# Edge loop of a graph attention layer: running sums rescaled and added to by VectorE in four fused operations

## The chip, the cores and the metric

The kernel runs on one core of a Trainium2 chip. The metric is the device time of one execution in microseconds; lower is better. A core has TensorE (matrix multiplies), VectorE (DVE), ScalarE (ACT), GpSimd (POOL) and SyncE (SP), each with an instruction queue of its own, and they wait for each other by semaphores.

## The reference, cut to what matters

One graph attention layer is followed by a mixture of experts. Only the first part touches the change:

```python
h = (x @ W).reshape(N, HEADS, HEAD_DIM)              # N = 6250, HEADS = 4, HEAD_DIM = 64
e = leaky_relu(alpha_s[src] + alpha_d[dst], 0.2)     # 200000 edges, sorted by dst, and a loop edge per node
m = segment_max(e, dst)
ex = exp(e - m[dst])
alpha = ex / (segment_sum(ex, dst) + 1e-16)
out = segment_sum(h[src] * alpha[:, :, None], dst)
x = x + out.reshape(N, 256) + bias
```

After it comes a layer norm, a router that picks 2 of 6 experts for each node, and three dense layers per expert.

## The kernel before

**Phases.** First the node rows h (with their attention terms) are computed and written to DRAM as node_rows, 260 numbers a node: 4 heads of 65, of which the 65th is a sum of weights. Then the edge loop runs, from about 124 to 2118 us of the trace. Then come the routing and the experts.

**The edge loop.** Nodes lie in 49 windows of 128, one window's nodes on the 128 partitions. Edges lie in 196 groups of 1024, 8 tiles of 128. A step handles one group for one window; a group that spans two windows takes two steps, so there are 244 steps. GpSimd (L700) fetches, with 8 indirect transfers a group, the node rows of the edges' sources into one of 4 slots (raw). SyncE relays: it tells GpSimd that a slot is free (L603), and ScalarE that a group has landed (L606).

**A step** goes through the engines in this order. ScalarE copies the scores out of the landed rows (L857); TensorE turns them (L1144); VectorE runs a scan that gives a maximum per segment (L1441); TensorE turns it back (L1104) and picks it up per node (L1108). VectorE forms the new maximum of the window, and how much it rose (L1485 to L1500). ScalarE makes of the rise a factor keep = exp(-rise) (L873, L875). TensorE looks the maximum up for each edge (L1137); VectorE and ScalarE make weights (L1449 to L1468, L890); VectorE multiplies the rows by them in four parts (L1474), and TensorE adds them up per node, by one-hot matrices, into a PSUM bank, 128 x 260 (L1096).

**The running sums.** acc holds 260 numbers a node for all windows. Two steps behind, ScalarE multiplies the four heads of the step's window by keep, each head with its own factor, one number per partition (L886, four instructions of 65 columns), and signals scaled. Then VectorE adds the PSUM bank (L1509, one instruction of 260 columns) and signals added. ScalarE waits for the last added before it rescales again, since a window often stays the same from step to step.

**The order.** Each engine's order is the order of the code: act_iter, pe_iter and dve_iter each hold one step's instructions, among them those of the steps before and after (on(-1), on(-2), on(1)). The loop body is six such steps (UNROLL), so the seam of the loop comes every sixth step. Which window a step has, and which slot, is data: each engine's queue reads these numbers from a list in SBUF (window_of L1413, slot_of L1416 on VectorE; L866, L852, L853 on ScalarE), and computes addresses with register operations. In the trace these are rows of the queue: TENSOR_LOAD, FUSED_REGOPS, SEQ_ASSERT on DVEq and ACTq. In VectorE's program the two reads for a step stand just behind the addition of the step before, and the scan just behind them.

The wait ahead of the addition and the addition itself:

```python
dve.wait_ge(scaled, k - 1)
dve.wait_ge(agg_ps, k - 1)
dve.nop(nofuse=True)
dve.tensor_tensor(acc_w, acc_w, bank[6 + u % 2][:, 0:ROW], ALU.add).then_inc(added, 1)
```

## Time and profile before

| | us |
|---|---|
| median of 3 runs | 2666.5 (2664.07 to 2668.49) |
| the profiled execution, whole | 2663.5 |
| its span, first to last instruction | 2661.7 |
| edge loop's gathers, first to last start | 124.2 to 2093.1 |
| mean granted TensorE clock over the span | 0.896 |

Busy time is the time in which an engine's data path works. A view of one line shows how often it ran, with shortest, median and longest duration in ns, when it first and last started, and until what its engine sat idle before it. Rows with DVEq or ACTq are the queue's own work, and are not counted as busy. An idle time is put down to the one who came last by the semaphores, and a queue that is busy with its own work does not show there. A granted clock of 1.00 is TensorE's level of 2.4 GHz, 0.50 that of 1.2 GHz; a mean between them is a mixture in time.

### The profile page before, as it was taken

The page shows a single profiled execution, that of the slowest core. Times are in us where ns is not written, and L with a number is a line of the kernel's source. Part 1 is how long each engine was busy: PE and PEld are TensorE (multiplying, and loading weights), DVE is VectorE, ACT ScalarE, POOL GpSimd, SP SyncE. Part 2 cuts the span into 40 slices and gives each one's busy share as a digit, 9 for nine tenths or more (in the row PEclk, how much of TensorE's full clock was granted, in tenths as well). Part 3 has the DMA queues.
Part 4 walks back from the last instruction along what each step waited for, and adds up shares of the span by engine and source line. Part 5 has one row for each costly group of instructions (what it writes and reads, how often), then busy time and mean ns, then how long its engine had stood idle before and what let it go on. Part 6 is the DMA issues. An engine that isn't in the chain of part 4 may idle for free. (4 is left out here: it accounts for less than half of the span.)

```text
span 2661.7 us, 63889 instructions
## 1 busy us (share of the span) xinstructions
PE 2078.2 (78%) x16788; PEld 1581.2 (59%) x16789; DVE 1693.9 (64%) x5500; ACT 1014.3 (38%) x3113; POOL 1781.5 (67%) x1823
## 2 busy tenths in 40 slices
PE   5547777778778787888888888888888756888795
PEld 4435555556555565666666666666666535767675
DVE  5545556566666676667777777778777754554422
ACT  3422323333333333333333434444444344555342
POOL 1167777777777777777777777777777335665654
PEclk9868888888888898989899999999999967999898
DMA  4574434443444344443444444443344334555454
GB/s 157 176 190 110 110 108 108 109 108 109 108 109 109 108 108 108 109 109 108 108 109 109 108 108 109 109 109 108 109 109 110 93 118 114 115 106 106 106 83 60
DMA packets 163807, 297.37 MB, mean 112 GB/s; under 512 B 40897, under 2 KB 102559, under 8 KB 163681
## 3 DMA queue, kind: packets, MB, share of 16 engines
q0 software_dynamic: 96384, 238.58, 35.6%
q1 hardware_dynamic: 55616, 53.73, 6.9%
q10 hardware_dynamic: 11712, 4.01, 0.6%
q8 instruction: 33, 0.54, 0.1%
q14 instruction: 62, 0.50, 0.1%
HBM read 250.36 MB, written 47.42 MB: 112 GB/s over the span
## 5 line engine op out<-in xcount | busy, mean ns | idle before, releaser
L700 POOL DMA_INDIRECT arena<-node_rows,column_data x1568 | 1482.4, 945 | 574.3 <-issue 476.1
L1096 PE MATMUL bank<-arena 128*128 128x260 f32 x3904 | 1054.0, 417 | 1.0 <-DVE arena L1474 1.0
L1096 PEld LDWEIGHTS bank<-arena 128*128 128x128 f32 x3904 | 781.6, 209 | 201.7 <-DVE arena L1474 84.1
L1474 DVE SCALAR_TENSOR_TENSOR arena<-bank,arena 128x512 f32<-128x512 f32 x976 | 663.4, 682 | 0.4 <-issue 0.4
L1441 DVE TENSOR_TENSOR_SCAN scan_ring<-flag_ring,bank 32x128 f32<-32x128 f32 x244 | 99.5, 408 | 469.6 <-PE bank L1144 462.8
L1429 DVE TENSOR_TENSOR arena<-bank,col_ring 128x512 f32<-128x512 f32 x488 | 325.8, 668 | 17.0 <-ACT col_ring L844 17.0
L893 ACT ACTIVATE arena<-bank 128x1024 bf16<-128x1024 bf16 x244 | 249.7, 1023 | 221.8 <-PE bank L1118 221.8
L886 ACT ACTIVATE acc<-acc,keep x976 | 260.6, 338 | 186.7 <-DVE acc L1509 120.4
L857 ACT ACTIVATE score_ring<-arena 128x32 f32 x244 | 63.0, 258 | 585.5 <-SPq L606 478.1
L1118 PE MATMUL bank<-ident_b,arena 128*128 128x128 bf16 x1952 | 211.2, 237 | 88.3 <-DVE arena L1429 84.9
L760 POOL DMA_INDIRECT out_dram<-arena x108 | 172.2, 1594 | 140.3 <-DMA out_dram<-arena 67.6
L1216 PE MATMUL bank<-arena,column_data 128*128 128x256 f32 x864 | 216.1, 408 | 0.0
L1137 PEld LDWEIGHTS bank<-parts,arena 128*128 128x128 bf16 x5856 | 183.2, 96 | 37.7 <-issue 1.0
L1118 PEld LDWEIGHTS bank<-ident_b,arena 128*128 128x128 bf16 x1952 | 123.3, 104 | 134.1 <-DVE arena L1429 102.9
L1144 PE MATMUL bank<-ident,score_ring 128*32 128x128 f32 x244 | 68.9, 282 | 167.5 <-ACT score_ring L857 167.3
L1216 PEld LDWEIGHTS bank<-arena,column_data 128*128 128x128 f32 x864 | 175.1, 208 | 25.5
L1137 PE MATMUL bank<-parts,arena 128*128 x5856 | 182.9, 166 | 0.8 <-issue 0.8
L741 POOL DMA_INDIRECT slot_rows<-arena x98 | 105.6, 1078 | 101.0 <-DVE arena L1620 73.0
L1126 PE MATMUL bank<-ident_b 128*128 128x512 bf16 x488 | 172.0, 439 | 0.0
L1108 PE MATMUL bank<-seg_ring,arena 128*128 128x4 bf16 x1952 | 86.8, 166 | 100.8 <-DVE seg_ring L1453 100.8
L1108 PEld LDWEIGHTS bank<-seg_ring,arena 128*128 128x128 bf16 x1952 | 66.2, 98 | 127.4 <-DVE seg_ring L1453 127.4
L890 ACT ACTIVATE bank<-zexp 128x32 f32<-128x32 f32 x244 | 48.8, 200 | 226.0 <-DVE zexp L1461 224.3
(249 smaller groups left out, 2017.6 us busy)
## 6 DMA issues: line engine op xcount, KB each, us to landing
arena<-node_rows,column_data POOLq DMA_INDIRECT x1568
arena<-slot_rows SPq DMA_DIRECT2D x54, 258.0 KB, 2.9
node_rows<-acc SPq DMA_DIRECT2D x7, 910.0 KB, 10.5
arena<-in_x SPq DMA_DIRECT2D x7, 768.0 KB, 4.7
column_data<-in_x SPq DMA_DIRECT2D x7, 768.0 KB, 5.2
out_dram<-acc SPq DMA_DIRECT2D x7, 768.0 KB
ew<-in_L_ffn_expert_w SPq DMA_DIRECT2D x18, 256.0 KB
flag_rows<-ew SPq DMA_DIRECT2D x8, 512.0 KB, 8.4
```

Source lines behind the costliest of these rows:

```text
L700: pool.indirect_dma_start(raw(g % SLOTS)[:, j * ROW:(j + 1) * ROW], None, node_rows, bass.IndirectOffsetOnAxis(ap=idx_tab[:, g * TILES + j ...
L760: pool.indirect_dma_start(out, bass.IndirectOffsetOnAxis(ap=name_of[j % 4][:, s:s + 1], axis=0), og[j % 2][:, s * DIM:(s + 1) * DIM], None ...
L886: last = act.activation(part, part, ACT.Copy, scale=keep[:, r * HEADS + h:r * HEADS + h + 1])
L893: act.activation(onehot_t(u + 1), bank[(u + 1) % 2][:, :].bitcast(bf16), ACT.Copy).then_inc(oht_set, 1)
L1096: last = pe.matmul(bank[6 + v % 2][:, 0:ROW], onehot32(v)[:, j * P:(j + 1) * P], weighted(v)[:, j * ROW:(j + 1) * ROW], start=(j == 0), st ...
L1108: last = pe.matmul(bank[3][:, 64 + j * HEADS:64 + (j + 1) * HEADS], onehot(u, j), seg_ring[:, u % 2 * Q + j * HEADS:u % 2 * Q + (j + 1) * ...
L1118: last = pe.transpose(bank[(u + 1) % 2][:, :].bitcast(bf16)[:, j * P:(j + 1) * P], onehot(u + 1, j), ident_b[:, :])
L1126: pe.matmul(bank[6 + v % 2][:, 0:512], ident_b[:, :], ident_b[:, :].unsqueeze(1).to_broadcast([P, 4, P]), start=True, stop=True)
L1137: last = pe.matmul(bank[2][:, 256 + j * 8:256 + j * 8 + 8], onehot_t(u)[:, j * P:(j + 1) * P], parts3[:, bass.ds(w * 24 + part * 8, 8)], s ...
L1216: last = pe.matmul(to_bank[:, m * TT:(m + 1) * TT], w[j % 2][:, kk * 256 + m * P:kk * 256 + (m + 1) * P], frm[j % 2][:, kk * TT:(kk + 1) * ...
L1429: dve.tensor_tensor(onehot32(u + 1)[:, part * half * P:(part + 1) * half * P].rearrange("p (j n) -> p j n", n=P), iota_ps.unsqueeze(1).to_ ...
L1474: dve.scalar_tensor_tensor(parts[:, q, 0:HEAD_DIM], weight[:, q, :].to_broadcast([P, 2 * HEADS, HEAD_DIM]), CAP, rows[:, q, 0:HEAD_DIM], A ...
```

## The change

VectorE does the rescaling and the addition together: for each head one scalar_tensor_tensor, acc = acc x keep + PSUM, on 65 columns. ScalarE's four rescalings, its read of the window number for them and the semaphore scaled are gone. keep gets three slots in place of two, as it is read later than it was. In place of scaled and agg_ps VectorE waits for keep_set, agg_ps and the last added.

```diff
-        keep = sb("keep", 2 * HEADS)
+        keep = sb("keep", 3 * HEADS)
@@ act_iter
-                    act.activation(keep[:, (1 - r) * HEADS:(2 - r) * HEADS], rise_up[:, :], ACT.Exp, scale=-1.0).then_inc(keep_set, 1)
-                if on(-2):
-
-                    u2 = (u - 2) % UNROLL
-                    w = window_of(it + (u - 2) // UNROLL, u2)
-                    act.wait_ge(keep_set, k - 1)
-                    if on(-3):
-                        act.wait_ge(added, k - 2)
-                    act.nop(nofuse=True)
-                    for h in range(HEADS):
-                        part = acc[:, bass.ds(w * ROW + h * HC, HC)]
-                        last = act.activation(part, part, ACT.Copy, scale=keep[:, r * HEADS + h:r * HEADS + h + 1])
-                    last.then_inc(scaled, 1)
+                    act.activation(keep[:, (u - 1) % 3 * HEADS:((u - 1) % 3 + 1) * HEADS], rise_up[:, :], ACT.Exp, scale=-1.0).then_inc(keep_set, 1)
@@ dve_iter
-                    acc_w = acc[:, bass.ds(w2 * ROW, ROW)]
-                    dve.wait_ge(scaled, k - 1)
+                    dve.wait_ge(keep_set, k - 1)
                     dve.wait_ge(agg_ps, k - 1)
+                    if on(-3):
+                        dve.wait_ge(added, k - 2)
                     dve.nop(nofuse=True)
-                    dve.tensor_tensor(acc_w, acc_w, bank[6 + u % 2][:, 0:ROW], ALU.add).then_inc(added, 1)
+                    for h in range(HEADS):
+                        part = acc[:, bass.ds(w2 * ROW + h * HC, HC)]
+                        last = dve.scalar_tensor_tensor(part, part, keep[:, (u - 2) % 3 * HEADS + h:(u - 2) % 3 * HEADS + h + 1],
+                                                        bank[6 + u % 2][:, h * HC:(h + 1) * HC], ALU.mult, ALU.add)
+                    last.then_inc(added, 1)
```

VectorE's program, from the addition of a step (L1509) through the reads of window and slot number to the scan of the next step (L1441), before. ISA is a register operation of the queue.

```order
L1509 ISA
L1509 TENSOR_TENSOR acc<-acc,bank 128x260
L1413 TENSOR_LOAD lists
L1413 ISA x2
L1416 TENSOR_LOAD lists
L1416 ISA x2
L1441 SCALAR_TENSOR_TENSOR scan_ring<-flag_ring,bank 32x128
```

The same place after the change. Lines of the edge loop have numbers lower by 12 (L1401 and L1404 are the old L1413 and L1416, the scan is L1429), and the line of the addition is now L1500:

```order
L1500 ISA
L1500 SCALAR_TENSOR_TENSOR acc<-acc,keep,bank 128x65
L1500 ISA
L1500 SCALAR_TENSOR_TENSOR acc<-acc,keep,bank 128x65
L1500 ISA
L1500 SCALAR_TENSOR_TENSOR acc<-acc,keep,bank 128x65
L1500 ISA
L1500 SCALAR_TENSOR_TENSOR acc<-acc,keep,bank 128x65
L1401 TENSOR_LOAD lists
L1401 ISA x2
L1404 TENSOR_LOAD lists
L1404 ISA x2
```

Three register operations and three engine instructions more stand ahead of the two reads, and the scan comes right behind them as before.

ScalarE's program, between the score copy (L857) and the exponential (L890), before:

```order
L873 ACTIVATE rise_up<-rise 128x4
L875 ACTIVATE keep<-rise_up 128x4
L866 TENSOR_LOAD lists
L866 ISA x2
L886 ISA
L886 ACTIVATE acc<-acc,keep 128x65
L886 ISA
L886 ACTIVATE acc<-acc,keep 128x65
L886 ISA
L886 ACTIVATE acc<-acc,keep 128x65
L886 ISA
L886 ACTIVATE acc<-acc,keep 128x65
```

And after, from the score copy on, where the exponential is L878:

```order
L857 ACTIVATE score_ring<-arena 128x32
L873 ACTIVATE rise_up<-rise 128x4
L875 ACTIVATE keep<-rise_up 128x4
L878 ACTIVATE bank<-zexp 128x32
L881 ACTIVATE arena<-bank 128x1024
```

The read of the window number (L866) and four pairs of register operation and rescaling are gone; the rest keeps its order.

## Rows read from the trace of the kernel before

**Rows 1.** The page, part 1: busy time of each engine.

```profile
PE 2078.2 (78%) x16788; PEld 1581.2 (59%) x16789; DVE 1693.9 (64%) x5500; ACT 1014.3 (38%) x3113; POOL 1781.5 (67%) x1823
```

**Rows 2.** The gathers' line L700, whole trace.

```profile
L700 POOL DMA_INDIRECT arena<-node_rows,column_data x1568: 940/946/961, 124.2 to 2093.1; - x196
...
  issue: 476.1, 1563
...
  SPq L603: 11.3, 4
```

**Rows 3.** Who waited for whom: engine, line waited for, total us, times, longest.

```profile
ACT score_ring L857 <- SPq L606: 478.1, 126, 6.1
```

**Rows 4.** Lines L1441 (scan) and L857 (score copy), 1440 to 2110 us.

```profile
L1441 DVE TENSOR_TENSOR_SCAN scan_ring<-flag_ring,bank x93: 407/408/409, 1446.6 to 2105.8; 32x128 f32<-32x128 f32 x93
...
  PE bank L1144: 105.7, 91
...
  PE bank L1144: 10.6, 7
```

**Rows 5.** Busy time by stretch: from:to, length, each engine, granted clock, DMA.

```profile
1446.60:2105.80 659.20, 570.56 (x5522) 427.72 (x5521) 513.71 (x1657) 274.76 (x922) 489.74 (x518) 0.97 0.41 110
2008.18:2016.47 8.29, 6.91 (x58) 5.26 (x59) 5.63 (x19) 3.08 (x11) 6.44 (x7) 0.79 0.42 114
1873.78:1915.54 41.76, 35.85 (x362) 26.89 (x360) 33.45 (x109) 17.83 (x62) 31.40 (x35) 1.00 0.40 109
```

**Rows 6.** Timeline of one step's end: start, length, engine, line, idle before.

```profile
1878.46 0.26 ACT L857 ACTIVATE score_ring<-arena 128x32 f32 x1 [0.93 <-issue]
...
1879.74 0.42 DVE L1509 TENSOR_TENSOR acc<-acc,bank 128x260 f32 x1 [0.30 <-issue]
...
1880.01 0.27 PE L1144 MATMUL bank<-ident,score_ring 128*32 128x128 f32 x1
...
1881.26 0.41 DVE L1441 TENSOR_TENSOR_SCAN scan_ring<-flag_ring,bank 32x128 f32<-32x128 f32 x1 [1.10 <-PE bank L1144]
```

**Rows 7.** Timeline: the next two scans, and row sums at half clock.

```profile
1888.58 0.41 DVE L1441 TENSOR_TENSOR_SCAN scan_ring<-flag_ring,bank 32x128 f32<-32x128 f32 x1 [1.10 <-PE bank L1144]
...
1895.20 0.41 DVE L1441 TENSOR_TENSOR_SCAN scan_ring<-flag_ring,bank 32x128 f32<-32x128 f32 x1 [0.73 <-PE bank L1144]
...
2011.07 4.58 PE L1096 MATMUL bank<-arena 128*128 128x260 f32 x12
```

**Rows 8.** VectorE's queue at 1879.55, 1879.63, 1879.76, 1879.8 to 1881.1, 1881.14.

```profile
L1508 DVEq EVENT_SEMAPHORE  x1: 50/50/50, 1879.6 to 1879.6; - x1
...
L1509 DVEq FUSED_REGOPS  x1: 57/57/57, 1879.6 to 1879.6; - x1
...
L1413 DVEq FUSED_REGOPS  x1: 53/53/53, 1879.8 to 1879.8; - x1
...
L1413 DVEq TENSOR_LOAD <-lists x1: 300/300/300, 1879.9 to 1879.9; - x1
L1413 DVEq FUSED_REGOPS  x1: 190/190/190, 1880.2 to 1880.2; - x1
...
L1416 DVEq SEQ_ASSERT  x1: 23/23/23, 1881.1 to 1881.1; - x1
```

**Rows 9.** Timeline of a step whose rows had come late.

```profile
1217.07 1.07 ACT L886 ACTIVATE acc<-acc,keep  x4 [0.59 <-ACT keep L875]
1218.16 0.20 ACT L890 ACTIVATE bank<-zexp 128x32 f32<-128x32 f32 x1
...
1217.94 0.19 DVE L1461 TENSOR_TENSOR zexp<-zlr,bank 128x32 f32<-128x32 f32 x1
```

**Rows 10.** Groups of instructions: busy us, mean ns, idle before, releaser.

```profile
L886 ACT ACTIVATE acc<-acc,keep x976 | 260.6, 338 | 186.7 <-DVE acc L1509 120.4 <-ACT keep L875 62.8 <-issue 3.5
...
L1459 DVE SCALAR_TENSOR_TENSOR zlr<-zsum 128x32 f32<-128x32 f32 x244 | 46.8, 192 | 0.0
...
L1742 DVE SCALAR_TENSOR_TENSOR arena<-bank,arena,waug 128x256 f32<-128x256 f32 x54 | 23.6, 479 | 73.0 <-PE bank L1257 67.5 <-DMA out_dram<-arena 5.5
```

More of the change, by code:

```diff
@@ L509, in gnn_moe_program @@
          scores_set, top_set, tope_set, lr_set, newmax_set, rise_set, rise_cut, keep_set, ex_ps, zsum_set, zlr_set,
-         z_set, wexp_set, w_set, msg_set, agg_ps, scaled, added) = (
+         z_set, wexp_set, w_set, msg_set, agg_ps, added) = (
             sem(n) for n in ("cols_set onehot_set oht_ps oht_set score_ps scanned scan_ps seg_set px_ps "
                              "scores_set top_set tope_set lr_set newmax_set rise_set rise_cut keep_set "
-                             "ex_ps zsum_set zlr_set z_set wexp_set w_set msg_set agg_ps scaled added").split())
+                             "ex_ps zsum_set zlr_set z_set wexp_set w_set msg_set agg_ps added").split())
         p3_stats, p3_var, p3_std, p3_rstd, p3_yn, p3_yt_ps, p3_yt, p3_rh_ps, p3_rh, p3_lg_ps = (
```

## The prediction

> **What bounds the kernel now.** I read the page's first part, then who waits for whom, then the edge loop stage by stage, because the change touches only that loop. The page shows no full engine [rows 1]. The loop has 244 steps over 196 groups of 1024 edges. GpSimd fetches the rows of a group with 8 indirect transfers, 1568 in all, each 945 ns, and nearly all of its idle time before them is its own issue, 476 us; for a free slot it waited 11 us in four places [rows 2]. One transfer every 1.25 us makes 10.0 us a group, from 124.2 to 2093.1. So through most of the loop the gathers set the pace and the other engines wait: ScalarE waited 478 us for rows that had not landed [rows 3].
>
> That doesn't hold to the end. Edges are sorted by destination and the later windows of 128 nodes hold fewer, so a late group touches more windows and needs more steps. In the stretch from 1446.6 to 2105.8 there are 93 scans, so 92 steps in 659.2 us, 7.17 us each; at 10.0 us a group that is 1.4 steps a group, where the mean of the loop is 244 / 196 = 1.24. TensorE waited for the row scores in 7 of them only, 10.6 us together [rows 4]. Six steps in a row without a half-clock stretch and without such a wait took 41.8 us, 6.96 us each, at a granted clock of 1.00 [rows 4, 5]. The mean clock of the stretch, 0.97, means some 40 us at the lower level. One such step took 8.29 us at 0.79, where the step in the same place of the loop took 7.32 [rows 5 to 7]; in it a run of twelve row sums took 4.58 us [rows 7]. At 3.4 us of half clock a step that is about 12 steps, 0.97 us dearer each. The stretch thus adds up: 92 x 6.96 = 640, plus 12 x 0.97 = 12, plus 7 left for late rows. From 1447 on it is the step, not the gather, that sets the time.
>
> **What sets a step.** VectorE idles 105.7 us before its scan, in 91 steps, put down to TensorE's score transpose (L1144) [rows 4]. That looks like room for more VectorE work, and it is not. In the step of rows 6 the transpose was done at 1880.28, the running-sum addition ended at 1880.16, and the scan began at 1881.26. Between them VectorE's queue was reading two numbers from SBUF (L1413 and L1416), 300 ns and 190 ns and a check each, and its last check was still at work at 1881.14 [rows 8]. The queue reaches the wait before the scan only then. In this step it was last by 0.9 us. The step after the next took 6.62 us, from the scan at 1888.58 to the one at 1895.20, with 0.73 us idle before it [rows 7]; there the transpose and the queue come in at about the same time, so there too more work in the queue is time.
>
> **The change part by part.** (1) Removed on ScalarE: four rescalings a step, 976 in all and 261 us of busy time [rows 10], one read of the window number, and the wait for the last addition. ScalarE is not late in the stretch that counts: its score copy starts 1.5 us before the transpose that needs it [rows 6]. Where rows come late it does these things before the exponential: the four rescalings until 1218.14, the exponential at 1218.16, with its input ready at 1218.13 [rows 9]. So even there it gives back about 0.03 us, and the gathers hide that. I cost it at nothing; in the late stretch the most it could be is the same few hundredths in 92 steps, 3 us.
>
> (2) Added on VectorE's data path: four fused operations of 65 columns in place of one addition of 260 (0.42 us) [rows 6]. No row has this form. From below: a fused operation on 32 columns takes 192 ns; from above: one with a scalar of its own per partition and a PSUM operand takes 479 ns on 256 columns [rows 10]. By its 65 columns it is near the lower one; I take 240 ns. Neighbours overlap by some 0.08 us, so four end 0.3 us later than the one did, and the queue needs 1.0 us more for its reads after that: hidden. The Trainium skill, "VectorE: DVE Perf Modes", section on the TRN2 errata, speaks against splitting: each instruction pays a fixed cost, with 120 + columns cycles for PSUM sources. By it the old addition is 396 ns (the trace has some 420) and four of 65 are 771 ns, 0.38 us more a step; it would be paid only if the data path were what comes last.
>
> (3) Added in VectorE's queue: three more pairs of register operation and issue, and one more wait, since three semaphores replace two. This lands on the path. A pair costs 0.13 us: the register operation of L1509 began at 1879.63 and the next one, behind the issue, at 1879.76; the wait before it began at 1879.55, 0.08 us ahead [rows 8]. Together 3 x 0.13 + 0.07 = **0.46 us a step**. Bounds: 0.08 a pair (the 57 ns of the register operation and a gap) and 0.05 for the wait give 0.3; 0.17 a pair and 0.09 give 0.6. I take 0.46, since its rows are this very place.
>
> (4) The new wait on the last addition and the wait on the factor (keep_set) are for things a step old; they hold nothing up. Nor does the third slot of keep.
>
> **The sum.** After the change a full-clock step takes 6.96 + 0.46 = 7.42 us: 92 x 7.42 = 683. The 12 half-clock steps were waiting for TensorE, which hides the 0.46, so each adds 0.97 - 0.46 = 0.51: 6 us. The 7 us for late rows are gone, because the step is now slower than the gather. That makes 689 against 659: +29.5. The last two additions stand alone at the end and cost +0.5 together; while the step catches up with the gathers at the start of the stretch about 1 us is absorbed. **+29 us.** The slower steps hold the slots longer, so GpSimd should now wait some 25 us for slots, but that wait is the same delay, not a second one. The later phases only shift. The profiled execution took 2663.5 us, 3.0 below the median of the runs shown: 2692.5 in its own terms, **2695.5** at the median of 2666.5. With 0.3 a step: 92 x 7.26 + 12 x 0.67 = 676, +17. With 0.6: 92 x 7.56 + 12 x 0.37 = 700, +41.
>
> **The rivals.** *Hidden, no change.* The 1.1 us idle before the scan takes all of it: either the queue issues the extra operations while it reads from SBUF, or those reads end early enough anyway. For it: the idle time is there in every step. Against: in rows 8 nothing else of the queue begins between two parts of a read, and the scan starts within 0.1 us of the last check. It decides wherever the transpose is later than the queue by 0.46 us, as in the half-clock steps. It gives 2666.5 to 2668. The Trainium skill, "Advanced Engine Details and Errata", section Sequencer Loop, says that other engine instructions can be read and queued while a control instruction executes; by it this rival would win. I give it 8%, as the trace does not bear it out in this place.
>
> *The data path binds.* If a fused operation of 65 columns costs nearly what L1742 costs for 256, 0.48 us, spaced 0.40, four end 1.68 us after the first began. In the step of rows 6 that is 1881.4, while the queue is through at 1881.6. In the step that ends with the scan at 1895.20 the addition began 1.15 us before it (0.42 busy, 0.73 idle), so four would end 0.53 us after the old scan time and the queue 0.46 us after it: the data path decides from about 0.46 us an operation. At 0.55 us each, more than any row of that kind, it is 0.35 us a step more, 92 x 0.35 = 32: 2728. Against it is the 192 ns row. 7%.
>
> *ScalarE's relief shows.* Faster by up to the 3 us of (1) and nothing lands on VectorE: 2663. 2%, since it needs the first rival as well.
>
> **How the numbers follow.** Forecast 83%, hidden 8%, data path 7%, relief 2%. A measurement of this kernel tells about 0.2%, 5 us. Faster 0.02, same 0.09, slower 0.89: a hundredth of the forecast is left to small values. The bounds of 0.3 and 0.6 give 2683 and 2707. TensorE waits a little longer in each step, so the number of half-clock stretches may rise as in earlier, slacker parts of the loop; six more at 0.51 are 3 us. I widen the range by that above, and by 7 below for a cost partly hidden where the transpose is last: 2676 to 2711.
>
> **What would show it.** The new line L1500 with 976 operations of about 0.24 us; six undisturbed steps at 44.5 us; scans of the stretch starting right after the last check of L1404; GpSimd's waits for a slot up from 11 to some 35 us and its last gather near 2115; the last addition near 2147; POOL and DVE after it unchanged but shifted; ScalarE 261 us less busy. A scan that starts at the old spacing in spite of four operations would make the first rival right; operations of 0.45 us or more the second. A step rate that changed before 1400 too would refute the picture of a loop that the gathers pace.

## The result and the profile after

| | before | changed |
|---|---|---|
| median | 2665.3 us (2661.6 to 2668.5) | 2700.7 us (2697.3 to 2702.6) |
| ratio | | 1.0133, 95% interval 1.012 to 1.0146 |
| profiled execution, whole | 2663.5 us | 2702.6 us |

The change costs 35.4 us between the medians and 39.1 us between the two profiled executions. Line numbers have moved: the scan is L1429 now, the transpose of the scores L1132, the reads L1401 and L1404, the additions L1500. The page, part 1, of the changed kernel, against [rows 1]:

```profile
PE 2083.9 (77%) x16788; PEld 1583.4 (59%) x16789; DVE 1798.9 (67%) x6232; ACT 755.0 (28%) x2137; POOL 1782.2 (66%) x1823
```

ScalarE is 259 us less busy and VectorE 105 us more; neither says where 39 us come from. The new operations, from the groups of instructions (busy us, mean ns of one, idle before):

```profile
L1500 DVE SCALAR_TENSOR_TENSOR acc<-acc,keep,bank 128x65 f32 x976 | 207.9, 276 | 35.9 <-issue 31.0 <-ACT keep L875 3.4 <-PE bank L1084 1.5
```

They take 276 ns each. One step's end, from the timeline, the place of [rows 6]:

```profile
1962.13 0.85 DVE L1500 SCALAR_TENSOR_TENSOR acc<-acc,keep,bank 128x65 f32 x4
...
1962.89 0.27 PE L1132 MATMUL bank<-ident,score_ring 128*32 128x128 f32 x1
...
1963.74 0.41 DVE L1429 TENSOR_TENSOR_SCAN scan_ring<-flag_ring,bank 32x128 f32<-32x128 f32 x1 [0.76 <-PE bank L1132]
```

The four additions are over at 1962.98, the transpose at 1963.16, and the scan begins at 1963.74. VectorE's queue between them, against [rows 8], gives the first and last of the rows of each line:

```profile
L1500 DVEq FUSED_REGOPS  x4: 57/57/57, 1961.7 to 1962.1; - x4
...
L1401 DVEq TENSOR_LOAD <-lists x1: 300/300/300, 1962.3 to 1962.3; - x1
...
L1404 DVEq SEQ_ASSERT  x1: 23/23/23, 1963.6 to 1963.6; - x1
```

The four register operations of L1500 begin at 1961.72, 1961.85, 1961.99 and 1962.12 (0.13 to 0.14 apart); the first read's load at 1962.33; the last check of L1404 begins at 1963.60, takes 23 ns, and the scan follows some 0.1 us after its end. The queue is the last to come, and the scan begins 0.58 us after the transpose. This is the scan of u3 in the table below. In the kernel before, full-clock steps in that place have the scan 0.11 us after the transpose (median), with queue and transpose coming in together; in the places of [rows 6] and of the scan after it, u1 and u2, it was 1.0 and 0.8 us, and is 1.4 now.

The stretches of the trace (columns as in [rows 5]), changed kernel first, then two that were not shown of the kernel before. Steps 134 to 151 lie in the second row, the last 92 steps in the third:

```profile
400.00:800.00 400.00, 311.83 (x2698) 231.73 (x2695) 270.03 (x941) 85.71 (x270) 302.59 (x320) 0.88 0.40 108
1322.54:1450.75 128.21, 107.41 (x1018) 80.43 (x1019) 102.29 (x357) 32.43 (x102) 96.89 (x103) 0.95 0.40 108
1450.75:2143.01 692.26, 581.72 (x5523) 434.28 (x5522) 553.42 (x1932) 175.93 (x551) 487.31 (x516) 0.95 0.39 104
```

```profile
400.00:800.00 400.00, 313.53 (x2701) 231.85 (x2700) 251.73 (x811) 133.51 (x451) 302.53 (x321) 0.87 0.40 108
1320.17:1446.61 126.44, 106.16 (x1022) 79.40 (x1021) 94.88 (x307) 49.53 (x166) 95.48 (x101) 0.96 0.40 109
```

Up to 800 us the gathers pace both kernels, 302.6 and 302.5 us of GpSimd in 400 us. The last 92 steps take 692.3 us against 659.2 [rows 5], 33.1 more. The line of the gathers, against [rows 2], and the lines of the scan and the score copy from 1440 us on, against [rows 4]:

```profile
L700 POOL DMA_INDIRECT arena<-node_rows,column_data x1568: 940/946/962, 124.5 to 2127.7; - x196
...
  issue: 471.3, 1547
...
  SPq L603: 50.4, 20
```

```profile
L1429 DVE TENSOR_TENSOR_SCAN scan_ring<-flag_ring,bank x94: 407/408/409, 1442.6 to 2143.0; 32x128 f32<-32x128 f32 x94
...
  PE bank L1132: 60.2, 61
  issue: 36.7, 33
...
  SPq L606: 6.3, 5
```

The last gather is 34.6 us later. GpSimd waits 50.4 us for slots, in 20 places, where it was 11.3 in 4.

A table for the rest of the text. It is worked out from the starts of the scans of the last 92 steps: the median time from one scan to the next, by place in the loop body of six, over steps with no half-clock stretch. "Sum" adds the six medians. A dash means that no step of the loop body had a full clock in that place; every pass of the changed kernel and of the two-fused one had a half-clock stretch in it, so the 44.6 was put together from different passes and not measured in one.

| kernel | u0 | u1 | u2 | u3 | u4 | u5 | sum | 92 steps |
|---|---|---|---|---|---|---|---|---|
| before | 7.11 | 7.48 | 7.32 | 6.61 | 6.63 | 6.61 | 41.8 | 659 |
| changed | 7.56 | 7.89 | 7.94 | 7.08 | 7.08 | 7.09 | 44.6 | 692 |
| changed, reads ahead | 7.57 | 6.78 | 6.66 | 6.60 | 6.60 | 6.60 | 40.8 | 653 |
| before, queue only | 7.39 | - | 7.86 | 6.92 | 6.91 | 7.06 | - | 681 |
| before, data path only | 7.11 | 7.49 | 7.32 | 6.62 | 6.64 | 6.62 | 41.8 | 660 |
| one fused | 7.19 | 7.51 | 7.39 | 6.69 | 6.70 | 6.69 | 42.2 | 662 |
| two fused | 11.12 | - | 7.54 | 7.19 | 6.82 | 6.84 | - | 728 |
| two fused, shifted | 7.31 | 7.63 | 7.57 | 6.83 | 6.83 | 6.97 | 43.1 | 676 |
| before, reads ahead | 7.12 | 6.60 | 6.60 | 6.60 | 6.60 | 6.60 | 40.1 | 653 |
| before, all reads ahead | 7.11 | 6.98 | 6.79 | 6.60 | 6.60 | 6.60 | 40.7 | 653 |
| changed, all reads ahead | 7.56 | 6.87 | 6.93 | 6.60 | 6.60 | 6.60 | 41.2 | 654 |

u0 is the place behind the loop's seam; u1 and u2 end the steps in which the addition needs a window read of its own.

### The profile page after: what moved, and what is told of

Read it like the earlier page. It is cut to its first block and busy times, and to the rows that moved or that the text cites. A ratio compares the mean times of both kernels' runs of the same rounds, so it can differ in the third digit from the quotient of the medians.

```text
span 2700.6 us, 62446 instructions
## 1 busy us (share of the span) xinstructions
PE 2083.9 (77%) x16788; PEld 1583.4 (59%) x16789; DVE 1798.9 (67%) x6232; ACT 755.0 (28%) x2137; POOL 1782.2 (66%) x1823
## 5 line engine op out<-in xcount | busy, mean ns | idle before, releaser
L700 POOL DMA_INDIRECT arena<-node_rows,column_data x1568 | 1482.4, 945 | 608.6 <-issue 471.3
L1084 PE MATMUL bank<-arena 128*128 128x260 f32 x3904 | 1067.9, 422 | 0.9 <-DVE arena L1462 0.9
L1084 PEld LDWEIGHTS bank<-arena 128*128 128x128 f32 x3904 | 789.9, 211 | 205.8 <-DVE arena L1462 84.3
L1429 DVE TENSOR_TENSOR_SCAN scan_ring<-flag_ring,bank 32x128 f32<-32x128 f32 x244 | 99.5, 408 | 393.6 <-PE bank L1132 325.9
L878 ACT ACTIVATE bank<-zexp 128x32 f32<-128x32 f32 x244 | 49.1, 201 | 782.0 <-DVE zexp L1449 782.0
L1500 DVE SCALAR_TENSOR_TENSOR acc<-acc,keep,bank 128x65 f32 x976 | 207.9, 276 | 35.9 <-issue 31.0
L857 ACT ACTIVATE score_ring<-arena 128x32 f32 x244 | 63.1, 258 | 505.1 <-SPq L606 367.4
L1132 PE MATMUL bank<-ident,score_ring 128*32 128x128 f32 x244 | 68.8, 282 | 137.5 <-ACT score_ring L857 137.2
```

The costliest lines, as they stand in the source:

```text
L700: pool.indirect_dma_start(raw(g % SLOTS)[:, j * ROW:(j + 1) * ROW], None, node_rows, bass.IndirectOffsetOnAxis(ap=idx_tab[:, g * TILES + j ...
L1084: last = pe.matmul(bank[6 + v % 2][:, 0:ROW], onehot32(v)[:, j * P:(j + 1) * P], weighted(v)[:, j * ROW:(j + 1) * ROW], start=(j == 0), st ...
L1500: last = dve.scalar_tensor_tensor(part, part, keep[:, (u - 2) % 3 * HEADS + h:(u - 2) % 3 * HEADS + h + 1], bank[6 + u % 2][:, h * HC:(h + ...
```

## The experiments

Three theories. **Q**, that of the prediction: VectorE's queue works off three more address-and-issue pairs and one more wait ahead of the two reads that the scan stands behind. **D**: the data path, four operations with a fixed cost each. **W**: waits. Either a new wait of VectorE costs, or ScalarE's rescalings matter in a way the trace hides. The ratio is to the kernel before, timed on the same chip beside each run. Three chips were used, on which the kernel before had medians of 2665.1, 2661.7 and 2663.8 us, so two kernels are best compared by their ratios.

**The reads moved out of the way.** The changed kernel; nothing is left out, and the additions are as they were. Where the step begins, the numbers are taken from ahead in place of the reads (not shown).

```diff
...
                 weigh(1)
+                if 0 <= u < UNROLL - 1 and on(0) and on(1):
+                    ahead["s"] = slot_of(it, u)
...
                 weigh(2)
+                if 0 <= u < UNROLL - 1 and on(0) and on(1):
+                    ahead["w"] = window_of(it, u + 1)
```

> The changed kernel, with VectorE's reads of the next step's slot and window number moved ahead into the step's weighing (behind the second and third multiplication), for five steps of six. Theory Q (the additions delay the scan because the reads stand behind them in VectorE's queue): the full-clock step falls from 7.08 to about 6.6 us, the scans wait for the transpose again, and the whole comes below the kernel before, about 2657 to 2663 us. Theory D (the four operations' own time on the data path delays the scan): the step stays near 7.1 us and the time near 2700. Theory W (the new waits, or ScalarE's missing work, shift the step): near 2700 as well.

Measured: 2660.4 us, ratio 0.9982 (0.9973 to 0.999). The additions' group, the gathers' line and one pass, of this kernel:

```profile
L1504 DVE SCALAR_TENSOR_TENSOR acc<-acc,keep,bank 128x65 f32 x976 | 208.1, 276 | 31.1 <-issue 27.6 <-ACT keep L875 2.0 <-PE bank L1084 1.5
...
L700 POOL DMA_INDIRECT arena<-node_rows,column_data x1568: 942/946/972, 123.8 to 2092.4; - x196
...
  SPq L603: 10.3, 2
...
1746.75:1787.55 40.80, 35.85 (x361) 26.88 (x360) 35.95 (x126) 11.44 (x36) 30.75 (x34) 1.00 0.40 109
```

The 976 operations take the same 276 ns, and the loss is gone: the gathers end at 2092.4 again. A pass takes 40.8 us, where the sum for the changed kernel is 44.6. D and W have no room for 35 us here, since every operation and every wait of the change is still in it. The step behind the seam, whose reads can't be moved within the body, keeps its 7.57 us.

**The queue's work alone.** The kernel before, with three one-column operations that need an address from a register and write to a scratch tile.

```diff
+                    for h in range(3):
+                        dve.tensor_single_scalar(spare_col[:, h:h + 1], state[:, bass.ds(w2 * 8 + 4 + h, 1)], 1.0, ALU.mult)
                     dve.tensor_tensor(acc_w, acc_w, bank[6 + u % 2][:, 0:ROW], ALU.add).then_inc(added, 1)
```

> The kernel before, with three more one-column operations with a register address each ahead of the old addition; they write to a scratch tile and nothing is left out. Q: 3 x 0.13 = 0.39 us a step more, full-clock step 7.0 us, about 28 us more than before: 2694. D: three short operations are some 0.2 us of data path, hidden or at most 10 us: 2665 to 2675. W: no change, 2665.

Measured: 2687.2 us, ratio 1.0089 (1.0071 to 1.0107). The group of the scratch operations, and their register operations in the queue:

```profile
L1511 DVE TENSOR_SCALAR spare_col<-state 128x1 f32 x732 | 77.4, 147 | 23.7 <-issue 22.1 <-PE bank L1097 1.6
...
L1511 DVEq FUSED_REGOPS  x568: 57/57/75, 176.1 to 2139.6; - x190
```

They are 77 us of busy time in all, where the change adds 105, and two thirds of the loss are there. In a step that ends at 1850.11 the register operations of the four begin at 1847.66, 1847.81, 1847.94 and 1848.08, 0.14 to 0.15 us apart. The loss is less than the 2694 that I expected, and the trace shows why: 732 operations have 568 register operations. In u0, u3, u4 and u5 the queue shows one row less than in u1 and u2. In u3 and u4 the step grows by 0.28 to 0.31 us and not by 3 x 0.13 = 0.39: the first scratch operation has no register operation of its own there, and from the wait ahead of it to the next register operation it is 0.12 us, where the wait alone takes 0.08, so such an operation costs some 0.04. What spares it the register operation is not shown. In u5 the time of the third pair is there (0.45 us in all), though not its row.

**The data path's work alone.** The kernel before, with the addition made three times as long and written to scratch, so that the running sums are left out.

```diff
-                    dve.tensor_tensor(acc_w, acc_w, bank[6 + u % 2][:, 0:ROW], ALU.add).then_inc(added, 1)
+                    dve.tensor_tensor(long_out[:, :].rearrange("p (a n) -> p a n", a=3), acc_w.unsqueeze(1).to_broadcast([P, 3, ROW]),
+                                      bank[6 + u % 2][:, 0:ROW].unsqueeze(1).to_broadcast([P, 3, ROW]), ALU.add).then_inc(added, 1)
```

> The kernel before, with the one addition made three times as long (780 columns, about 0.94 in place of 0.42 us) and written to a scratch tile, so that the running sums are left out; queue work is the same. Q: no change, 2665 (within 3 us). D: 0.5 us a step more, like the change or worse, 2700 to 2710. W: no change.

Measured: 2665.7 us, ratio 1.0001 (0.9991 to 1.0011). The group and one pass:

```profile
L1510 DVE TENSOR_TENSOR long_out<-acc,bank 128x780 f32<-128x780 f32 x244 | 234.3, 960 | 22.4 <-issue 20.8 <-ACT acc L887 1.4
...
1836.55:1878.39 41.84, 36.06 (x362) 26.95 (x360) 36.79 (x108) 17.87 (x62) 31.54 (x34) 1.00 0.39 109
```

0.54 us more data path a step, as one operation, cost nothing: 41.84 us a pass against 41.76 [rows 5]. The change adds 0.43 (0.85 against 0.42). D falls.

**Fewer, longer operations.** The changed kernel with one fused operation of 260 columns.

```diff
-                    for h in range(HEADS):
-                        part = acc[:, bass.ds(w2 * ROW + h * HC, HC)]
+                    for h in range(1):
+                        part = acc[:, bass.ds(w2 * ROW + h * 260, 260)]
...
```

> The changed kernel with one fused operation of 260 columns in place of four of 65; it takes the first head's factor for all heads, so the other heads' factors are left out. The new waits and ScalarE's missing work stay. Q: only the extra wait is left, 0.07 us a step, some 4 us over the kernel before: 2669. D: one operation of about 0.47 us, about 2667. W: near 2700.

Measured: 2667.8 us, ratio 1.0011 (1.0 to 1.0023). The group and one pass:

```profile
L1501 DVE SCALAR_TENSOR_TENSOR acc<-acc,keep,bank 128x260 f32 x244 | 116.7, 478 | 31.2 <-issue 27.1 <-ACT keep L875 2.3 <-PE bank L1084 1.8
...
1837.14:1879.35 42.21, 35.83 (x361) 26.89 (x360) 33.87 (x109) 11.46 (x36) 32.02 (x34) 1.00 0.39 108
```

Same number of columns, same waits, one pair as before: 0.11% remains. By the table u3 to u5 take 6.69 us here and 7.08 in the changed kernel: three pairs are 0.39 us, **0.13 a pair**. The rest, 0.08 us over before's 6.61, goes with the extra wait: in the queue of the changed kernel the row of the added wait (L1496) begins at 1961.57 and that of the wait behind it at 1961.63, 0.07 us apart.

**ScalarE's relief alone.** The kernel before with its four rescalings and the window read for them left out.

```diff
-                    w = window_of(it + (u - 2) // UNROLL, u2)
...
-                    for h in range(HEADS):
-                        part = acc[:, bass.ds(w * ROW + h * HC, HC)]
-                        last = act.activation(part, part, ACT.Copy, scale=keep[:, r * HEADS + h:r * HEADS + h + 1])
-                    last.then_inc(scaled, 1)
+                    act.activation(spare_col[:, 0:1], keep[:, r * HEADS:r * HEADS + 1], ACT.Copy).then_inc(scaled, 1)
```

> The kernel before with ScalarE's four rescalings and its read of the window number for them left out (one short copy stands in, to carry the signal), so the sums are not rescaled. Q and D: ScalarE is not on the path, no change within 3 us: 2665. W (ScalarE's work matters to the step): faster by up to 10 us.

Measured: 2662.6 us, ratio 1.0004 (0.9995 to 1.0014). Some 260 us of ScalarE's work less gain nothing that can be measured. W falls, but for the 0.07 us a step of the extra wait, which is part of Q.

**The same move of the reads in the kernel before.** The diff is the one of the first experiment.

> The kernel before with the same move of VectorE's reads as in e1, and nothing else changed. Q: in the steps between seams the transpose now is last by itself, so these stay at 6.6 us; only the steps at the loop's seam (7.3 to 7.5 us) fall by 0.5 to 0.9 us. The same as e1 within 3 us: 2657 to 2661, so that the change costs nothing once the reads are out of the way. If ScalarE's four rescalings had a price of their own, e1 would be faster than this one.

Measured: 2655.0 us, ratio 0.9973 (0.9962 to 0.9983), below the kernel before and the changed one. The gathers' line and one pass:

```profile
L700 POOL DMA_INDIRECT arena<-node_rows,column_data x1568: 940/946/962, 124.6 to 2092.8; - x196
...
1749.25:1789.38 40.13, 35.77 (x362) 26.92 (x360) 33.59 (x109) 17.85 (x62) 30.39 (x33) 1.00 0.40 109
```

The pass loses 1.6 us (40.1 against 41.8), but the time only 0.27%: the last gather starts at 2092.8, as before [rows 2]. The gathers now set the pace nearly to the end, and what is won is the tail of steps behind the last one. The 2655.0 is under the 2657 to 2661 that I expected, on a chip where the median of the kernel before is 3.4 us lower than on that of the first experiment. Between this kernel and the changed one with the same move lies about 0.1%, and the intervals overlap: once the queue is clear, this pair doesn't show a cost of the change. By the table u0 keeps it, 7.57 against 7.12 us.

**Two and ten operations: a surprise.** The loop over the pieces with 2 pieces of 130 columns, and with 10 of 26.

```diff
-                    for h in range(HEADS):
-                        part = acc[:, bass.ds(w2 * ROW + h * HC, HC)]
+                    for h in range(2):
+                        part = acc[:, bass.ds(w2 * ROW + h * 130, 130)]
...
```

> The changed kernel with two fused operations of 130 columns in place of four of 65; each takes one head's factor for two heads, so half the factors are left out. Q: one pair and one wait more than before, 0.13 + 0.07 = 0.20 us a step, full-clock step 6.8 us, some 11 to 13 us over the kernel before: 2677. D: two operations of about 0.34 us end as late as the four of 65 less 0.2 us, about halfway as well; it can't tell D from Q alone, but gives the slope.

> The changed kernel with ten fused operations of 26 columns, each with one head's factor (columns at a head's border take the neighbour's). Q: nine pairs and a wait, 9 x 0.13 + 0.07 = 1.24 us a step, full-clock step 7.9 us, 119 us over the kernel before by the same sum over steps: about 2785. If the queue may hold no more than some eight operations it could be more.

Measured: two, 2753.6 us, ratio 1.035 (1.0332 to 1.0368), slower than four. Ten, 2902.4 us, ratio 1.0907 (1.0883 to 1.0931), over 100 us above what was expected. Two operations can't load the data path or the queue more than four. One pass of the two-fused kernel comes first below; its clock is 0.91. Then the queue of instruction packets, the scan's group, and the queue at the loop's seam (L784) and just behind it, of the kernel with two:

```profile
1746.29:1794.96 48.67, 39.21 (x360) 29.32 (x360) 34.58 (x114) 11.44 (x36) 32.13 (x34) 0.91 0.35 96
...
q14 instruction: 239, 1.96, 0.2%
...
L1429 DVE TENSOR_TENSOR_SCAN scan_ring<-flag_ring,bank 32x128 f32<-32x128 f32 x244 | 99.5, 408 | 507.5 <-PE bank L1132 281.2 <-issue 226.3
...
L784 DVEq COMPARE_BRANCH  x1: 56/56/56, 1740.1 to 1740.1; - x1
...
L784 DVEq FUSED_REGOPS  x1: 74/74/74, 1743.4 to 1743.4; - x1
...
L1404 DVEq FUSED_REGOPS  x2: 57/124/190, 1744.1 to 1745.8; - x2
L1404 DVEq TENSOR_LOAD <-lists x1: 300/300/300, 1744.2 to 1744.2; - x1
```

The same row of the queue of instruction packets of the changed kernel, and of the kernel with ten:

```profile
q14 instruction: 60, 0.49, 0.1%
```

```profile
q14 instruction: 242, 1.98, 0.2%
```

At 1740.1 the branch at the end of the body; the body's first instruction at 1743.4, 3.3 us later. Then the load of L1404 at 1744.2, over at 1744.5, and the register operation behind it at 1745.8. Both come once in every pass (medians 2.9 and 1.3 us; a seam without a stop takes 0.3). The instruction queue moved 239 packets of 8.2 KB in place of 60. **Theory F**, to be tested next: VectorE holds two blocks of its program, of 256 instructions each; where the body lies in three, each pass fetches blocks anew, and the queue stands still. Counted in the programs, the body of the two-fused kernel is instructions 831 to 1107, and the stop inside it comes ahead of number 837. With boundaries at 837, 1093 and 1349 it lies in three blocks, and so does the ten-fused one, 991 to 1363. The changed one (871 to 1171), the one-fused one (811 to 1075) and the one before (802 to 1059) lie in two. The Trainium skill, "Runtime: NRT & Kernel Launch", section Instruction fetch mechanics, says of it that the store is refilled in blocks of 256 instructions and holds two, and that a taken branch to a block outside them has to fetch it before execution goes on; the trace agrees, with the 3.3 us at the seam. The number of blocks and their size are the page's; the place of the boundary is read from the stop ahead of 837.

**The body shifted.** Theory F says what to do: put something ahead of the loop. The same 24 memsets of one column each, once, ahead of VectorE's loop should make the two-fused kernel fast and the one-fused slow.

```diff
             dve.wait_ge(flags_out, 16 * CHUNKS * HEADS)
+            for n in range(24):
+                dve.memset(spare_col[:, n:n + 1], 0.0)
```

> The kernel with two fused additions of 130 columns (again the factors of heads 0 and 2 for two heads each, so the sums are not the reference's), with 24 one-column memsets ahead of VectorE's loop over the steps. They are the only difference: they push the loop 23 instructions further along in VectorE's program and do nothing else (about 3 us, once). Theory F (the loop's instructions are fetched in blocks of 256, of which two are held; in the two-fused kernel the loop's 277 instructions begin 6 ahead of a boundary and so lie in three blocks, which shows as a stop of about 3 us at the loop's end and one of 1.3 us at its seventh instruction in every pass): the loop now begins behind that boundary and lies in two blocks, the packets of the instruction queue fall from 239 to about 60, both stops go, and the time is what one more pair of address and issue than before's costs: 2665 + 0.2 x 60 = 2677 us (2670 to 2685). Rival (the two-fused kernel is slow for what its additions do, 130 columns each): 2754 us as before, 2745 to 2760.

> The kernel with one fused addition of 260 columns (the first head's factor for all heads, so the sums are not the reference's), with the same 24 memsets ahead of VectorE's loop. Its loop has 265 instructions; unshifted it lay in two blocks and took 2667.8 us, ratio 1.0011. Theory F: pushed by 23 it begins 3 instructions ahead of a boundary and ends 5 behind the one after the next, so it lies in three blocks: instruction packets rise from about 60 to about 240, and the time rises by what the two-fused kernel lost, about 77 us: 2745 us (2715 to 2765). Rival (position means nothing): 2668 to 2672 us, with the 3 us of the memsets.

Measured: two-fused shifted 2686.6 us, ratio 1.0089 (1.0069 to 1.0108), down from 1.035. One-fused shifted 2767.1 us, ratio 1.038 (1.0361 to 1.0399), up from 1.0011. Packets, the memsets, the seam and one pass of the two-fused kernel:

```profile
q14 instruction: 59, 0.48, 0.1%
...
L1399 DVE MEMSET spare_col<- 128x1 f32 x24 | 0.7, 59 | 15.2 <-DMA lists<-step_lists 15.2
...
L785 DVEq COMPARE_BRANCH  x1: 56/56/56, 1707.8 to 1707.8; - x1
L785 DVEq FUSED_REGOPS  x1: 74/74/74, 1708.0 to 1708.0; - x1
...
1666.47:1709.65 43.18, 36.09 (x361) 26.95 (x360) 34.67 (x114) 11.44 (x36) 32.73 (x35) 1.00 0.41 110
```

Packets and seam of the one-fused one, and below them its packets before the shift:

```profile
q14 instruction: 238, 1.95, 0.2%
...
L785 DVEq COMPARE_BRANCH  x1: 63/63/63, 1704.8 to 1704.8; - x1
...
L785 DVEq FUSED_REGOPS  x1: 74/74/74, 1708.3 to 1708.3; - x1
```

```profile
q14 instruction: 58, 0.48, 0.1%
```

The same 24 instructions, 0.7 us of work, gain 67 us in one kernel and cost 99 in the other (by the ratios 2.6 and 3.7%, 70 and 98 us). At the seam the two-fused kernel goes on after 0.2 us, the one-fused after 3.5 us. In the one-fused kernel the body is now 834 to 1098, and its second stop, some 1.9 us, stands again ahead of instruction 837. The boundary is a place in the program and not an operation. F holds. The two-fused kernel came out 10 us over the 2677 expected, and that is my sum of Q: I took 0.2 us in 60 steps. A pass of it takes 1.36 us more than before's, 0.23 a step for one pair and the wait, and in 92 steps that is 21 us. From the scan of step 150 to that of step 228 it takes 575.9 us, the unshifted kernel 629.6: 4.1 us more in each of the 13 passes. The two stops, less the 0.3 of an ordinary seam, are 3.9. In the unshifted kernel the clock is lower as well: 26 of the last 92 steps have a half-clock stretch in place of 15, and in the steps just behind the stops (u1) the mean granted clock was 0.61 to 0.78. The one-fused kernel lost more than the 77 us I expected since its stops are longer, 5.4 us a pass (medians of 3.5 and 1.9) against 4.2 (2.9 and 1.3) in the two-fused; why they are longer is open.

With F the kernel with ten roughly adds up as well: the passes of its last stretch take 52.9 to 54.0 us, all with half-clock stretches. At full clock I get 41.8, plus 6 x 9 pairs x 0.13 = 7.0, plus 6 x 0.08 for the wait, plus one stop of 3.2 at the seam less the ordinary 0.3: 52.2. It has no second stop; from its first instruction to the boundary at 1093 it is 102 instructions, where the others had 6 and 3.

**All reads ahead.** The move of the reads, and with it the window read that the first two steps of six make just ahead of the addition, to behind the first weighing. In the kernel before and in the changed one; nothing is left out. The moves of the first experiment are in it, and are not shown again.

```diff
                 weigh(0)
+                if u < 2 and on(-2) and on(0):
+                    ahead["w2"] = window_of(it - 1, u + UNROLL - 2)
```

> The kernel before with all of VectorE's list reads inside a pass moved off the end of the step: the slot and window reads as in the earlier run (2655.0 us, ratio 0.9973), and also, in the first two of every six steps, the read of the window that the addition writes, moved from just ahead of the addition to behind the first weighing, where VectorE's data path is busy 0.68 us with the weighing. Nothing is left out. Theory Q (the queue at the step's end binds): that read with its check is 0.55 us, twice in six steps: 1.1 us off a pass of 42 us in the step-bound part, some 10 to 14 passes: 2655 - 12 = 2643 us (2638 to 2650). Rival (with the slot and window reads away, the gathers or TensorE set the pace of these steps): 2655 us (2652 to 2658).

> The changed kernel (four fused additions) with the same reads all moved: as the earlier run with the reads moved (2660.4 us, ratio 0.9982), and the window read of the first two steps of six moved behind the first weighing too. Nothing is left out. Theory Q: with nothing queued behind the additions but at the loop's seam, the change costs only at the seam, 0.46 us a pass, and in the two steps that had the late window read: within 6 us of the kernel before with the same moves, 2643 to 2652 us. Rival (ScalarE's relief is worth something once VectorE's queue is out of the way): faster than the kernel before with the same moves, under 2640 us.

Measured: before with it 2656.8 us, ratio 0.9972 (0.9963 to 0.9982); changed with it 2661.6 us, ratio 0.9987 (0.9975 to 0.9999). No gain over the earlier move (0.9973 and 0.9982), so both my expectations (2643, and 2643 to 2652) were wrong, and the rival's 2655 for the kernel before held. The gathers and one pass, of the kernel before with it:

```profile
L700 POOL DMA_INDIRECT arena<-node_rows,column_data x1568: 940/946/963, 123.3 to 2092.6; - x196
...
1749.01:1789.65 40.64, 36.28 (x362) 26.89 (x360) 33.80 (x108) 18.04 (x62) 30.88 (x33) 1.00 0.41 109
```

The gathers begin their last transfer at 2092.6 as in every version with a clear queue, so there was no time to win but in the tail; and the pass became 0.5 us longer, not 1.1 shorter. u1 and u2 take 6.98 and 6.79 in place of 6.60. The late read had cost nothing any more: once the two other reads are gone, the queue gets to the scan in time, and u1 and u2 are at 6.60. Put between two weighings it seems to hold up VectorE's own next operations; that reading isn't tested. The two kernels of this pair, on the same chip, differ by 4.7 us, within the 6 that I had given; the seam's u0, 7.56 against 7.11 us in each pass, would make about that. The intervals of the ratios overlap. So a small loss at most, and no gain from ScalarE's relief.

## Why the prediction was right, and where it was off

**What bounds the step: right.** The queue, and in it the reads behind the addition. In the first experiment they are moved and nothing else changes: the loss goes. The page's 1.1 us of VectorE idle before the scan, put down to TensorE, was not room; the experiment with the queue alone turned three tiny operations a step into 22 us. In u3 to u5 there was no such idle time to mistake: queue and transpose came in together there, as I had read in [rows 7].

**ScalarE's relief, nothing: right**, by the experiment without rescalings (1.0004).

**The data path: hidden, right; its size was off.** I took 240 ns an operation and it is 276; four end 0.85 us after the first began, where I had 0.7. That is hidden all the same, as 0.54 us more as one operation cost nothing. By the formula in the Trainium skill, "VectorE: DVE Perf Modes", section on the TRN2 errata, I had an estimate of 771 ns for the four; the trace, with 0.19 us from one to the next and 0.85 from first start to last end, is close to it. The rival "the data path binds", from 0.46 us an operation, stayed far off.

**The queue's term: right in its size.** 0.13 us a pair, by four against one (0.39 / 3), and 0.08 net for the wait, against 0.07. Together 0.47; I had 0.46. The queue's rows agree: in a full-clock step of u4 it is 0.21 us from the wait ahead of the addition to the first row of the next read before, and 0.68 after. Nothing of it vanished, because queue and transpose came in together in the shortest steps (6.61 us, where the transpose alone gives 6.60). The prediction had read that from one step [rows 7]; by the medians of u3 to u5 it holds in all three places. Six undisturbed steps were to take 44.5 us; the sum of the medians is 44.6. The rival "hidden" rested on the sentence in the Trainium skill, "Advanced Engine Details and Errata", section Sequencer Loop, on queueing while a control instruction executes. Here neither the register operations nor the reads ran beside each other; their rows follow in line, and each is paid, while the additions on the data path ran beside the reads.

**The sum: low, and in part not to be told.** I had +29.5 for the last 92 steps, +0.5 for the drain and -1 at the start of the stretch. Measured, the profiled executions differ by 39.1:

- +33.1 in the 92 steps, where I had +29.5. By the passes of the table a full-clock step grows from 6.963 to 7.438 us: 92 x 0.475 = 43.7 (I had 92 x 0.46 = 42.3). What lies over the full-clock steps, half clock and late rows, falls from 659.2 - 640.6 = 18.6 to 692.3 - 684.3 = 8.0, by 10.6; I had 19 falling to 6, by 13, and no more half-clock steps than before, while there are 19 in place of 13. The 33.1 are clear of noise: the same 92 steps take 659.9 and 659.4 us in the kernels with the long addition and without rescalings. The two terms that were mis-sized are these: 0.475 us a step for 0.46 (1.4 us), and 10.6 us for 13 (2.4 us).
- +4.1 ahead of it, where I had -1: "while the step catches up with the gathers at the start of the stretch about 1 us is absorbed". One pair of executions can't tell this. The scan of step 151 starts at 1446.6 before and 1450.8 after, but also at 1444.9 without rescalings, at 1449.9 with the long addition, whose steps are as before's, and at 1446.3 in the kernel with the queue's work alone, whose steps are longer. 2.4 of the 4.1 are there by the scan of step 134 (1320.2 before, 1322.5 after). The 17 steps between them took 126.4 us before, 128.2 after, and 125.0 (two fused, shifted) to 129.7 (before, reads ahead) in the other kernels that lie in two blocks. So it isn't shown that my 1 us was absorbed, nor that the stretch bound by the step began earlier than I had it.
- +1.9 behind the last scan. The last addition begins at 2117.7 before; the last four at 2154.8, from the timeline of the changed kernel:

```profile
2154.79 0.86 DVE L1500 SCALAR_TENSOR_TENSOR acc<-acc,keep,bank 128x65 f32 x4 [1.46 <-PE bank L1084]
```

They end 37.5 us later than the one did; the phases behind the loop add the last 1.6. From the last scan to the end the traces of all kernels here take 549.9 to 559.3 us, so this too is within what differs from one execution to the next.

The median moved by 35.4 and not by 39.1, since the profiled execution of the changed kernel is its slowest one and that of the kernel before is 1.8 under its median. Of the 35.4 the 92 steps make 33.1. The forecast of 2695.5 is 5.2 below the median of 2700.7, within its range. Other signs that I had named: GpSimd's waits for a slot 50.4 us where I had 35, its last gather at 2127.7 where I had 2115, the last additions at 2154.8 where I had 2147; six undisturbed steps in a row did not occur.

**What would have been missed.** No step of the prediction asked where VectorE's loop body lies in the program. The change makes it 43 instructions longer and moves it by 69. It stays within two blocks. Had it not, the time would have been some 70 to 100 us more, going by the two-fused and the one-fused kernel, for a reason that no row of the operations shows.

## What to carry to other kernels

Where an engine's idle time ahead of an instruction is put down to another engine, look into its own queue first: what it has to read and compute before it reaches the wait. Operations whose address has to be computed cost a place in that queue (0.13 us here, also for a single column) however small they are, so splitting one operation into four is dear where the queue is last, and cost 0.1 to 0.2% or nothing here once the reads of the next step are moved to a place where the data path is busy. And when a loop body changes in length, or the code ahead of it does, compare the packets of the instruction queue before anything else.

## What the runs showed of the hardware

- A loop body of VectorE that lies across three blocks of 256 instructions stops its queue once or twice in every pass, 2.9 to 3.5 us at the seam and 1.3 to 1.9 us at a boundary 6 or 3 instructions behind the body's first; 102 instructions behind it there was no second stop. Instruction packets rise from about 60 to about 240. 24 one-column memsets ahead of the loop brought it about (+99 us) or took it away (-67 us).
- A fused operation with a PSUM operand took 237 ns at 26 columns, 276 at 65, 345 at 130 and 478 at 260: about 1.04 ns a column and 208 ns fixed. Four of 65 in a row began 0.19 us apart.
- In VectorE's queue a register operation with the instruction it addresses took 0.13 us, an operation without one some 0.04, one more wait 0.07, and a number read from SBUF about 0.6 with its register operations and its check.
- The step of this loop has a second bound at 6.60 us, which shows in every kernel whose queue is clear, and there the scan follows the transpose by 0.11 us. It is in none of VectorE's queue rows; TensorE is busy 35.8 of 40.1 us in such a pass. In a step of the kernel before with the reads ahead TensorE waits 0.40 us for VectorE's segment scores and 0.24 us for its one-hot matrix, and then works without a break until the transpose that the next scan waits for. No run here changed TensorE's work, so what would lower this bound is not shown.

```profile
1764.64 0.40 PE L1118 MATMUL bank<-ident_b,arena 128*128 128x128 bf16 x4 [0.24 <-DVE arena L1429]
1764.88 0.59 PE L1126 MATMUL bank<-ident_b 128*128 128x512 bf16 x2
1765.34 2.90 PE L1096 MATMUL bank<-arena 128*128 128x260 f32 x12
1768.07 0.75 PE L1137 MATMUL bank<-parts,arena 128*128 x24
1768.68 0.27 PE L1144 MATMUL bank<-ident,score_ring 128*32 128x128 f32 x1
...
1769.05 0.41 DVE L1441 TENSOR_TENSOR_SCAN scan_ring<-flag_ring,bank 32x128 f32<-32x128 f32 x1 [0.68 <-PE bank L1144]
```
